# Row normalisation of attention moved between two engines, and the row shift the other way

**Profiler page.** One profiled execution on the slowest core, in us unless ns is written; L12 is line 12 of the kernel. 1 busy time (PEld: TensorE's weight loads), 2 busy tenths in 40 slices (PEclk: granted clock), 3 DMA queues, 4 the chain that ended last, 5 costly groups with the idle time before them and its releaser, 6 DMA issues.

```text
span 167.1 us, 2601 instructions
## 1 busy us (share of the span) xinstructions
PE 161.3 (97%) x965; PEld 135.0 (81%) x965; DVE 128.6 (77%) x217; ACT 93.8 (56%) x178; POOL 68.2 (41%) x79
## 2 busy tenths in 40 slices
PE   7998999899999999999999999999999999999994
PEld 6875787687888887888788887888788888888893
DVE  1334797999888877788888887588889888888612
ACT  3034477678557546537566655447576666665710
POOL 1016685287102295262425287251525252830420
DMA  4602221000000010000000110000000101000111
GB/s 138 208 0 53 77 64 62 0 4 2 2 0 0 4 63 0 0 0 4 0 0 22 43 65 1 0 0 0 0 6 2 63 3 64 0 0 0 63 67 63
DMA packets 2829, 4.76 MB, mean 29 GB/s; under 512 B 448, under 2 KB 1280, under 8 KB 2816
## 3 DMA queue, kind: packets, MB, share of 16 engines
q1 hardware_dynamic: 2304, 4.39, 7.6%
q10 hardware_dynamic: 512, 0.20, 0.6%
HBM read 2.49 MB, written 2.10 MB: 27 GB/s over the span
## 4 chain that ended last, share of the span: by engine, by line
PE 87%; DVE 9%; ACT 2%; issue 1%; POOL 0%; ACTq 0%; DVEq 0%; POOLq 0%
PE numer L347 23%; PE turned L327 15%; PE ring L231 9%; PE ring L233 8%; PE ring L232 8%; PE aux L293 4%; DVE negmax L720 3%; PE aux L354 3%; PE aux L243 2%; PE aux L237 2%; DVE P L728 2%; PE aux L360 2%; PE ring L237 2%; PE aux L231 2%; PE aux L233 2%; PE aux L232 2%
## 5 line engine op out<-in xcount | busy, mean ns | idle before, releaser
L877 POOL TENSOR_SCALAR shift<-negmax,rho 128x1 f32<-128x1 f32 x32 | 26.8, 838 | 72.0 <-DVE negmax L720 69.9
L720 DVE TENSOR_REDUCE negmax<-ring 128x1 f32<-128x1024 f32 x32 | 39.1, 1223 | 14.5 <-PE ring L233 14.0
L552 ACT ACTIVATE PT_hi<-turned 128x512 fp32r<-128x512 f32 x62 | 33.6, 596 | 14.9 <-PE turned L327 14.8
L544 ACT ACTIVATE P<-ring,shift 128x1024 f32<-128x1024 f32 x32 | 35.8, 1118 | 10.9 <-POOL shift L877 10.7
L735 DVE TENSOR_TENSOR PT_lo<-turned,PT_hi 128x512 fp32r<-128x512 f32 x62 | 39.6, 680 | 0.6 <-ACT PT_hi L552 0.4
L327 PE MATMUL turned<-identity,P 128*128 128x128 f32 x256 | 33.4, 273 | 0.0
L327 PEld LDWEIGHTS turned<-identity,P 128*128 128x128 f32 x256 | 29.6, 141 | 3.1
L231 PE MATMUL ring<-Z_hi,t_hi 128*128 128x512 f32 x64 | 26.7, 417 | 0.4 <-ACT P L544 0.3
L728 DVE TENSOR_SCALAR P<-P,rden 128x1024 f32<-128x1024 f32 x32 | 25.4, 792 | 1.1
L233 PE MATMUL ring<-Z_lo,t_hi 128*128 128x512 f32 x64 | 25.2, 394 | 0.0
L232 PE MATMUL ring<-Z_hi,t_lo 128*128 128x512 f32 x64 | 25.2, 393 | 0.0
(11 more groups left out here) (119 smaller groups left out, 202.4 us busy)
## 6 DMA issues: line engine op xcount, KB each, us to landing
out_dram<-result SPq DMA_DIRECT2D x7, 256.0 KB, 2.0
X<-x_dram SPq DMA_DIRECT2D x3, 512.0 KB, 4.3
X<-x_dram SPq DMA_DIRECT2D x2, 256.0 KB, 3.9
out_dram<-result SPq DMA_DIRECT2D x1, 192.0 KB, 1.9
w<-weights_dram SPq DMA_DIRECT2D x1, 128.0 KB, 5.2
wi<-inner_dram ACTq DMA_DIRECT2D x1, 64.2 KB, 5.4
pg_w<-pg_weights_dram ACTq DMA_DIRECT2D x1, 64.0 KB, 3.4
pg_b<-pg_bias_dram ACTq DMA_DIRECT2D x1, 64.0 KB, 5.0
```

Source lines behind the costliest of these rows:

```text
L544: nc.scalar.activation(P[:, n % P_BUFFERS, :], ring[:, n % 2, :], ACT.Exp, bias=shift[:, t:t + 1], accum_out=den[:, t:t + 1]).then_inc(pro ...
L552: nc.scalar.activation(PT_hi[:, group % GROUPS, half_chunks(half), k * TILE:(k + 1) * TILE], turned[:, columns(half)].rearrange("p (j r) - ...
L720: nc.vector.tensor_reduce(negmax[:, t:t + 1], ring[:, n % 2, :], AX.X, ALU.max, negate=True).then_inc(max_ready, 1)
L877: nc.gpsimd.tensor_scalar(shift[:, t:t + 1], negmax[:, t:t + 1], rho[:, b % 2, t:t + 1], rho[:, b % 2, t:t + 1], ALU.subtract, ALU.add).th ...
```

**Starting point.**

| what | value |
|---|---|
| time, median of three runs | 169.13 us (168.91 to 169.25) |
| profiled execution, span | 167.1 us |
| busy: TensorE (PE), weight load (PEld) | 161.3 us (97%), 135.0 us |
| busy: VectorE (DVE), ScalarE (ACT), GpSimd (POOL) | 128.6 us (77%), 93.8 us, 68.2 us |
| PE busy, 16 to 24 / 24 to 32 / 32 to 40 / 40 to 50 us | 7.67 of 8 / 7.76 of 8 / 7.26 of 8 / 9.76 of 10 |
| PE busy, 50 to 162 us | all of it |
| `shift` on POOL, 32 instructions (128x1) | 26.8 us, 838 ns each |
| `norm` on DVE, 32 instructions (128x1024) | 25.4 us, 792 ns each |
| `reciprocal` on DVE, 32 instructions (128x1) | 4.9 us, 154 ns each |
| waits of PE after the start: for AT_lo (DVE), P (ACT), t_lo (DVE) twice, pgT (DVE) | 0.7, 0.3, 0.2 and 0.2, 0.2 us |

**Reference program.**

```python
def L0(x):                                   # x: (4, 128, 1024) after reshape
    pairwise = theta(x).transpose(0, 2, 1) @ phi(x) / 1024   # 1024x1024, never formed by the kernel
    return x + conv(pairwise @ g(x))

def L1(x):
    theta, phi = conv1x1(x, theta_w, theta_b), conv1x1(x, phi_w, phi_b)
    scores = einsum('ncp,ncq->npq', theta, phi) / sqrt(128)
    attn = softmax(scores, axis=-1)          # max, shift, exp, sum, division: row by row
    f = einsum('npq,ncq->ncp', attn, x)
    return x + conv1x1(f, conv1_w, conv1_b)

return L1(L0(x))
```

**Patch.**

`norm` goes from VectorE to GpSimd for all tiles but the last; VectorE keeps the reciprocal of the row sums at the old place. `shift` goes from GpSimd to VectorE, right behind the row's maximum. GpSimd's queue begins with both parts of `low_x(1)`, then `norm(0)`; in the loop `norm(n + 1)` stands where `row_shift(n + 2)` stood.

```diff
                 dve.wait_ge(scores_ready, n + 1)
                 nc.vector.tensor_reduce(negmax[:, t:t + 1], ring[:, n % 2, :], AX.X, ALU.max,
                                         negate=True).then_inc(max_ready, 1)
-
-            def norm(n):
+                if t in (0, 3, 6):
+                    if b == 0:
+                        dve.wait_ge(first_rho, t // 3 + 1)
+                    else:
+                        dve.wait_ge(aux_free, aux_after(b, f"V{t // 3}"))
+                dve.wait_ge(max_ready, n + 1)
+                nc.vector.tensor_scalar(shift[:, t:t + 1], negmax[:, t:t + 1], rho[:, b % 2, t:t + 1],
+                                        rho[:, b % 2, t:t + 1], ALU.subtract, ALU.add).then_inc(shift_ready, 1)
+
+            def reciprocal(n):
                 t = n % TILES
                 dve.wait_ge(probs_ready, n + 1)
                 nc.vector.reciprocal(rden[:, t:t + 1], den[:, t:t + 1]).then_inc(rden_ready, 1)
+
+            def norm_last(n):
+                t = n % TILES
+                reciprocal(n)
                 dve.wait_ge(rden_ready, n + 1)
                 nc.vector.tensor_scalar(P[:, n % P_BUFFERS, :], P[:, n % P_BUFFERS, :],
                                         rden[:, t:t + 1], None, ALU.mult).then_inc(probs_normed, 1)
...
             row_max(0)
             row_max(1)
-            norm(0)
+            reciprocal(0)
             make_pg(1, 1)
...
                 if n + 1 < ALL - 1:
-                    norm(n + 1)
+                    reciprocal(n + 1)
...
-            norm(ALL - 1)
+            norm_last(ALL - 1)
...
-            def row_shift(n):
...
-                pool.wait_ge(max_ready, n + 1)
-                nc.gpsimd.tensor_scalar(shift[:, t:t + 1], negmax[:, t:t + 1], rho[:, b % 2, t:t + 1],
-                                        rho[:, b % 2, t:t + 1], ALU.subtract, ALU.add).then_inc(shift_ready, 1)
+            def norm(n):
+                t = n % TILES
+                pool.wait_ge(rden_ready, n + 1)
+                nc.gpsimd.tensor_scalar(P[:, n % P_BUFFERS, :], P[:, n % P_BUFFERS, :],
+                                        rden[:, t:t + 1], None, ALU.mult).then_inc(probs_normed, 1)
...
-            row_shift(0)
             low_x(1, 0)
-            row_shift(1)
             low_x(1, 1)
+            norm(0)
             for n in range(ALL - 1):
                 i, t = divmod(n, TILES)
-                if n + 2 < ALL:
-                    row_shift(n + 2)
+                if n + 1 < ALL - 1:
+                    norm(n + 1)
```

**Outcome.** Slower: a run takes 6.8% more time than it did.

The change made the kernel slower: 181.12 us (median of four runs, 179.34 to 182.4) against 169.08 us, 12.0 us more by the medians, and a ratio of 1.0678 with a 95% interval of 1.0642 to 1.0714. The ratios leave out a run that lies over 1.5% above the fastest of its kernel, which here is the one of 182.4 us and in the last experiment one of 182.16 us, the profiled one, so that no times by stage are given there.

The account below looks back on a forecast made before the run. TensorE was taken to bound the kernel from 50 to 162 us. About 0.5 us from the first long wait plus 0.5 us from the others, less 0.2 us at the start, left 0.8 us: 168.3 us, between 167.3 and 169.5 us.

Parts of the forecast that it names:

- The step that failed: On GpSimd: a normalisation of one input should cost about 1.2 us, by the 1.04 us cast of the same size.
- VectorE's relief in the first image: Between 20 and 42 us: some 2.6 us leave VectorE's queue; TensorE gets back about 0.5 us twice.
- The room in the last image: Last image: GpSimd's normalisation would end near 143.7 us, before the turn at 144.24 us, leaving 0.5 us.
- VectorE's relief buys nothing once TensorE looks full: From 50 to 162 us: TensorE is always busy and alone carries the chain of waits, so VectorE's savings gain nothing.
- The other side: Last image: at the 2.43 us addition's rate each tile waits 0.6 us, about 174 us; slower, chance 0.19.
- the first tile: At the start: its normalisation, now longer, is needed at once and may give back 0.2 us.
- other work in GpSimd's queue: Last image: tiles wait more than 0.6 us where GpSimd's queue holds other work; no separate size given.
- The shift, the other half: On VectorE between 20 and 42 us: three shifts replace three normalisations, about 0.2 us each by the reciprocal's 154 ns.

Follow-up runs that it names:

- the last experiment: Kernel after the change, but GpSimd divides only tiles 8 to 22, the two middle images, and VectorE the 17 others: 171.65 us, ratio 1.016.

**Why the prediction was wrong.**

**The step that failed.** The forecast was 168.3 us, faster by 0.8 us, on the ground that a division with one input would take about 1.2 us on GpSimd, as a cast of the same size took 1.04 us. It takes 2.85 us. The multiplication costs 2.5 ns a column, by 2.85 us for 1024 columns and 1.57 us for 512, where a copy costs at most 1.02 ns, by 1.04 us for 1024. In one kernel that ran both, the copy took 1.04 us, the multiplication by a constant 2.78 us and by a factor per row 2.85 us. The row's factor is 73 ns of the price, and an addition of two inputs of that size took less, 2.43 us: neither the factor nor the number of inputs set the price, the kind of instruction did. Why it is so long stays open.

**The main cause of the outcome** is this length. With GpSimd's multiplication replaced by a copy of the same tile, and all waits, signals and queues as the change has them, the kernel took 167.93 us: 1.0 us faster than before, and 13.2 us faster than the change's 181.12 us. The rest of the change therefore loses no time on balance. Nor does the long multiplication work by slowing VectorE: the row maximum took it 1.224 us after the change and 1.223 us before, its part of splitting the turned tile 0.684 and 0.680 us.

The Trainium skill says, in "GPSIMD Engine Reference", section "4.1 Engine selection", that GpSimd is about twice as slow as VectorE for an element-by-element operation with two inputs, and that with one input it is "roughly line-rate". The copy agrees, with 1.04 us for 1024 columns. The multiplication by a factor, which also has one input, took 2.85 us against VectorE's 0.79 us, and the measurement decides.

**What was right.** With a short instruction the forecast comes near: 0.8 us was expected from VectorE's relief in the first image, and the copy gave 1.0 us, 0.62 us of it by tile 8. The room in the last image was judged rightly too: with the copy TensorE had 0.75 us to spare for each tile of the last image, where 0.5 us was estimated. The claim that VectorE's relief buys nothing once TensorE looks full was slightly off: the copy won another 0.37 us between tiles 8 and 31, in stretches where TensorE counted as busy for all of the time. That the total came so near is in part luck, as this share was put at nothing.

**The other side was named, but too small.** The prediction priced a division at a 2.43 us addition's rate: 0.6 us more for each tile of the last image and about 174 us in all, in a case with a chance of 0.19. The real instruction is longer still. In the last image a tile went from 3.67 to about 4.3 us, 4.9 us in all from tile 22 on. The first image was hardly charged: 0.2 us for the first tile, and a mention that other work in GpSimd's queue would add to the wait. It lost 7.0 us by tile 8: 2.29 us for tile 0, where TensorE waited 1.95 us for the division; 2.95 us between tiles 3 and 4, behind 13.1 us of GpSimd work without a break; 0.86 us between tiles 4 and 5, where TensorE, after idling for 1.79 us, worked at a granted clock of 0.50; and 0.9 us in other places. The fall of the clock is not needed for the loss: an execution of the change at a mean granted clock of 1.00 took 179.34 us, 10.3 us more than before. In the two middle images, where jobs of the next image lie between the tiles, the same divisions cost 0.3 us from tile 8 to 22.

**The shift, the other half,** was charged 0.2 us and takes 0.27 us. In the change it does no harm, since VectorE is rid of the division. With the division put back on VectorE and only the shift moved, the kernel took 174.13 us: VectorE was then busy for 9.6 of 10 us between 50 and 60 us (9.1 before), TensorE's jobs for the next image waited for what VectorE made behind maximum, shift and division, which cost 2.8 us in the middle images, and one of its divisions ran into a GpSimd addition and took 2.45 us. The two halves of the change are therefore not independent, and their costs don't add up: the shift costs 5.2 us beside VectorE's division, and without it, in the kernel with the copy, none on balance.

**What to carry to other kernels.**

Take an engine's price for an operation from a row of that operation on that engine, not from one of the same size and the same number of inputs: a copy and a multiplication of 128x1024 on GpSimd differ here by a factor of 2.7. Then compare the whole chain from the last thing that releases it to the first that needs it with the work that the bounding engine has in between; here 4.7 us stood against 3.9 us in one stage, and in another the same instruction was hidden, so it cost 0.6 us a tile in the last image and nearly nothing in the middle ones. Look first for the stage without filler, and for the start, where a longer instruction is waited for in full.

**What was not expected of the hardware.**

- GpSimd's `tensor_scalar` on 128x1024 in float32 took 2.84 to 2.85 us in all 31 places, and 1.57 us on 512 columns; the copy took 1.04 us. An immediate factor saved only 73 ns.
- A VectorE division that began during a GpSimd addition took 2.45 us instead of 0.75 us. An in-order queue had kept these two apart before: the row's shift on GpSimd held the addition back until VectorE had divided. The sign stood in the trace of the kernel before, where divisions of 1.58 and 0.90 us ended 0.55 us after a GpSimd instruction beside them, as the one of 2.45 us did. It goes the other way too: GpSimd's shift took 0.37 us alone and 0.91 us beside a VectorE division.
- After 1.79 us in which TensorE idled, the granted clock was 0.50 for 2.6 us, and eight transposes took 1.97 us instead of 1.09 us. After 1.95 us of idling at the start it had stayed at 1.00.
